# Rounding on ScalarE instead of VectorE in the first layer's attentions, with other slots for 28 steps

## The edit

The rounding of the input rows and of the heads leaves VectorE's program and goes into ScalarE's, as two activations each (scale and add the constant; subtract it). A two-column tile holds the constant and its negative, and new semaphores tie the two engines. Besides, 28 steps of a batch get other slots. A negative slot is a step done before the batch's first scores, for a batch ahead. CROSS_SCORES is written otherwise but holds the same slots 44 to 59.

```diff
-        OWN_SCORES, CROSS_SCORES, OWN_KEYS, CROSS_KEYS = 0, ((44, 4), (48, 12)), 11, ((67, 4), (75, 12))
-        LOAD_ROWS, ROW_SCALES, ROUND_ROWS, TURN_ROWS, COPY_ROWS, MAKE_QK, SCALE_QK, MAKE_V, COPY_V, TURN_QK, COPY_QK = -29, -27, -22, -19, -18, -16, -16, -15, -13, -11, -11
-        SPLIT_SELF, STACK_FIRST, STACK_SECOND, STACK_THIRD = -11, -9, -8, -8
-        OWN_TWO, TURN_OWN_MAXIMA, OWN_ROWS, OWN_VALUES, COPY_OUT, TURN_OUT, OWN_HEADS, HEAD_SCALES, ROUND_HEADS = 3, 5, 6, 15, 17, 19, 21, 24, 24
-        TURN_HEADS, COPY_HEADS, MAKE_O, OWN_SUM, ROOT_A, OWN_END = 26, 26, 28, 28, 29, 29
-        LOAD_CONTEXT, MAKE_CROSS_K, ROTATE_K, SPLIT_KEYS, STACK_KEYS = 6, 14, 16, 17, 23
-        MAKE_CROSS_Q, ROTATE_Q, SPLIT_QUERIES, STACK_QUERIES = 31, 31, 33, 38
-        MAKE_CROSS_V, COPY_CROSS_V, CROSS_TWO, TURN_CROSS_MAXIMA, CROSS_ROWS = 59, 59, 59, 61, 61
-        CROSS_VALUES = (73, 82, 86, 88)
-        COPY_CROSS_OUT, CROSS_RECIPS, LAY_RECIPS, SPREAD_SUMS, CROSS_HEADS, MAKE_Y, CROSS_SUM, ROOT_X, CROSS_END = 88, 92, 93, 97, 97, 100, 100, 102, 106
-        STORE_ROWS, TURN_X2, COPY_X2, MAKE_LOGITS, KEEP_LOGITS = 107, 108, 108, 110, 113
+        OWN_SCORES, CROSS_SCORES, OWN_KEYS, CROSS_KEYS = 0, ((44, 16),), 11, ((67, 4), (75, 12))
+        LOAD_ROWS, ROW_SCALES, ROUND_ROWS, TURN_ROWS, COPY_ROWS, MAKE_QK, SCALE_QK, MAKE_V, COPY_V, TURN_QK, COPY_QK = -31, -26, -22, -18, -18, -16, -16, -14, -14, -12, -12
+        SPLIT_SELF, STACK_FIRST, STACK_SECOND, STACK_THIRD = -11, -10, -8, -6
+        OWN_TWO, TURN_OWN_MAXIMA, OWN_ROWS, OWN_VALUES, COPY_OUT, TURN_OUT, OWN_HEADS, HEAD_SCALES, ROUND_HEADS = 3, 6, 7, 16, 16, 19, 19, 22, 23
+        TURN_HEADS, COPY_HEADS, MAKE_O, OWN_SUM, ROOT_A, OWN_END = 26, 26, 27, 27, 28, 28
+        LOAD_CONTEXT, MAKE_CROSS_K, ROTATE_K, SPLIT_KEYS, STACK_KEYS = 6, 15, 16, 19, 28
+        MAKE_CROSS_Q, ROTATE_Q, SPLIT_QUERIES, STACK_QUERIES = 30, 33, 36, 44
+        MAKE_CROSS_V, COPY_CROSS_V, CROSS_TWO, TURN_CROSS_MAXIMA, CROSS_ROWS = 58, 60, 60, 61, 61
+        CROSS_VALUES = (74, 82, 84, 88)
+        COPY_CROSS_OUT, CROSS_RECIPS, LAY_RECIPS, SPREAD_SUMS, CROSS_HEADS, MAKE_Y, CROSS_SUM, ROOT_X, CROSS_END = 88, 94, 94, 98, 98, 100, 100, 103, 103
+        STORE_ROWS, TURN_X2, COPY_X2, MAKE_LOGITS, KEEP_LOGITS = 115, 109, 111, 113, 115
...
+            def round_rows_of(b):
+                if b == 0:
+                    act.wait_ge(shift_made, 1)
+                else:
+                    act.wait_ge(xq_turned, b)
+                act.wait_ge(scales_made, b + 1)
+                act.activation(whole[:, :], x0[b % 3][:, :], ACT.Identity, scale=qs[:, 2:3], bias=shift[:, 0:1]).then_inc(whole_made, 1)
+                act.wait_ge(whole_made, b + 1)
+                act.activation(xq[:, :], whole[:, :], ACT.Identity, bias=shift[:, 1:2]).then_inc(xq_made, 1)
+
+            def round_heads(b):
+                if b >= 1:
+                    act.wait_ge(oq_turned, b)
+                act.wait_ge(qo_made, b + 1)
+                act.activation(whole_o[:, :], heads_a[:, :], ACT.Identity, scale=qo[:, 2:3], bias=shift[:, 0:1]).then_inc(whole_o_made, 1)
+                act.wait_ge(whole_o_made, b + 1)
+                act.activation(oq[:, :], whole_o[:, :], ACT.Identity, bias=shift[:, 1:2]).then_inc(oq_made, 1)
...
             def row_scales_of(b):
                 dve.wait_ge(x0_loaded[b % 3], 16 * (b // 3 + 1))
                 if b >= 1:
+                    dve.wait_ge(whole_made, b)
                     dve.wait_ge(qk_copied, 2 * b)
...
-            def round_rows_of(b):
-                if b >= 1:
-                    dve.wait_ge(xq_turned, b)
-                dve.drain()
-                round_rows(dve, x0[b % 3][:, :], qs, whole[:, :], xq[:, :]).then_inc(xq_made, 1)
...
-            def round_heads(b):
-                if b >= 1:
-                    dve.wait_ge(oq_turned, b)
-                dve.drain()
-                round_rows(dve, heads_a[:, :], qo, whole_o[:, :], oq[:, :]).then_inc(oq_made, 1)
```

More of the change, by code:

```diff
@@ L598, in first_layer_attentions @@
         stats_a, stats_x = sb("stats_a", [P, 10]), sb("stats_x", [P, 10])
+        shift = sb("shift", [P, 2])
         x2_t = sb("x2_t", [P, KT, P])
@@ L606, in first_layer_attentions @@
             [sem(f"{n}_{u}") for u in range(3)] for n in ("x0_loaded", "kv_loaded", "stack_q_arrived", "stack_k_arrived", "maxrows_x_arrived"))
-        scales_made = sem("scales_made")
+        scales_made, whole_made, shift_made = sem("scales_made"), sem("whole_made"), sem("shift_made")
+        whole_o_made, qo_made = sem("whole_o_made"), sem("qo_made")
         xq_made, xq_turned, xq_copied = sem("xq_made"), sem("xq_turned"), sem("xq_copied")
@@ L1016, in _ @@
                     copy_out(b)
+                if (b := slots.batch_at(s, ROUND_HEADS)) is not None:
+                    round_heads(b)
                 if (b := slots.batch_at(s, COPY_HEADS)) is not None:
@@ L1020, in _ @@
                     copy_x2(b)
+                if (b := slots.batch_at(s, ROUND_ROWS)) is not None:
+                    round_rows_of(b)
                 if (b := slots.batch_at(s, COPY_ROWS)) is not None:
@@ L1122, in head_scales @@
                 row_scales(dve, heads_a[:, :], qo)
-                dve.tensor_scalar(qo[:, 3:4], t["mw4"][:, 3:4], qo[:, 0:1], None, ALU.mult)
-            def round_heads(b):
-                if b >= 1:
-                    dve.wait_ge(oq_turned, b)
-                dve.drain()
-                round_rows(dve, heads_a[:, :], qo, whole_o[:, :], oq[:, :]).then_inc(oq_made, 1)
+                dve.tensor_scalar(qo[:, 3:4], t["mw4"][:, 3:4], qo[:, 0:1], None, ALU.mult).then_inc(qo_made, 1)
             def own_sum(b):
@@ L1174, in keep_logits @@
                 dve.tensor_tensor(t["logits"][:, b, :], small_bank[:, 0:NE], t["bg"][:, :], ALU.add).then_inc(logits_kept, 1)
+            dve.memset(shift[:, 0:1], ROUND)
+            dve.memset(shift[:, 1:2], -ROUND).then_inc(shift_made, 1)
             for two in (two_a, two_x):
@@ L1198, in _ @@
                     head_scales(b)
-                if (b := slots.batch_at(s, ROUND_HEADS)) is not None:
-                    round_heads(b)
                 if (b := slots.batch_at(s, OWN_SUM)) is not None:
@@ L1216, in _ @@
                     row_scales_of(b)
-                if (b := slots.batch_at(s, ROUND_ROWS)) is not None:
-                    round_rows_of(b)
 def load_expert(queue, d, t, e):
```

## The program it belongs to

```python
def _bitlinear(x, w):              # ternary weights, 8-bit activations per row
    sw = 1.0 / jnp.clip(jnp.mean(jnp.abs(w)), 1e-05, None)
    wq = jnp.clip(jnp.round(w * sw), -1.0, 1.0) / sw
    sx = 127.0 / jnp.clip(jnp.max(jnp.abs(x), axis=-1, keepdims=True), 1e-05, None)
    xq = jnp.clip(jnp.round(x * sx), -128.0, 127.0) / sx
    return jnp.einsum('bse,oe->bso', xq, wq)

# causal self attention, 16 heads of 16: q, k, v = _bitlinear(x, w_q / w_k / w_v)
out = softmax(where(causal, q @ k.T / 4, -1e30)) @ v
x = layernorm(x + _bitlinear(out, w_o))
# cross attention over channels: 16 heads of 8 channels, 256 x 256 scores, rotary q and k
x = layernorm(x + wo @ (softmax(where(mask, q @ k.T / sqrt(8), -1e4)) @ v) + bo)
# then experts, and the second layer
```

## Where the time went without the edit

| | before |
|---|---|
| median of three runs | 1531.58 us (1531.34 to 1536.09) |
| the profiled execution's own time | 1540.8 us |
| its span | 1539.0 us |
| TensorE (PE) busy | 1311.3 us, 85% |
| VectorE (DVE) busy | 1002.6 us, 65% |
| ScalarE (ACT) busy | 642.2 us, 42% |
| GpSimd (POOL) busy | 458.8 us, 30% |
| mean granted TensorE clock | 0.922 |

### One profiled run, no edit

One profiled execution on the slowest core, in us unless ns is written; L12 is line 12 of the kernel. 1 busy time (PEld: TensorE's weight loads), 2 busy tenths in 40 slices (PEclk: granted clock), 3 DMA queues, 4 the chain that ended last, 5 costly groups with the idle time before them and its releaser, 6 DMA issues. The chain is left out here.

```text
span 1539.0 us, 29834 instructions
## 1 busy us (share of the span) xinstructions
PE 1311.3 (85%) x9313; PEld 890.4 (58%) x9313; DVE 1002.6 (65%) x3430; ACT 642.2 (42%) x1429; POOL 458.8 (30%) x619
## 2 busy tenths in 40 slices
PE   3568999999999945999999955788899975899997
PEld 1345666666665523666666633456666643788886
DVE  6468888888888543333333333688888752778886
ACT  2124555555554521322222323366666542443331
POOL 2243443433432003411111014666655320101100
PEclk8668999999999965999999986799999996899999
DMA  3343443443433135611111114965455321200000
GB/s 102 63 78 55 79 78 62 86 69 69 85 59 47 19 122 202 206 35 35 35 35 35 28 39 98 175 132 130 120 124 119 90 62 26 73 1 15 15 1 28
DMA packets 165946, 112.78 MB, mean 73 GB/s; under 512 B 32786, under 2 KB 155922, under 8 KB 165664
## 3 DMA queue, kind: packets, MB, share of 16 engines
q1 hardware_dynamic: 146816, 96.63, 28.4%
q0 software_dynamic: 3408, 9.31, 2.5%
q10 hardware_dynamic: 15568, 4.93, 1.5%
HBM read 46.48 MB, written 12.45 MB: 38 GB/s over the span
## 5 line engine op out<-in xcount | busy, mean ns | idle before, releaser
L931 ACT ACTIVATE first_probs<-pair 128x512 f32<-128x512 f32 x320 | 188.9, 598 | 159.7 <-PE pair L446 155.3
L1095 DVE CUSTOM_DVE_ANT_0 first_masked<-bank,kept_mask_q 128x256 bf16<-128x256 f32 x512 | 189.5, 416 | 18.7 <-PE bank L431 18.2
L431 PE MATMUL bank<-kept_stack_cross 96*128 96x256 bf16 x768 | 151.8, 281 | 18.5 <-DVE first_negmax_x L1095 9.7
L446 PE MATMUL pair<-kept_stack_cross 98*128 98x256 bf16 x768 | 148.4, 275 | 2.1 <-ACT second_probs L1983 1.9
L1499 PE MATMUL pair<-kept_w,experts_hidden_t 128*128 x312 | 141.8, 598 | 0.0
L1983 ACT ACTIVATE second_probs<-pair 128x512 f32<-128x512 f32 x192 | 111.9, 596 | 71.1 <-PE pair L446 68.8
L1541 ACT ACTIVATE experts_hidden_t<-bank,kept_b 128x128 f32<-128x128 f32 x156 | 44.8, 369 | 166.6 <-PE bank L1472 166.5
L431 PEld LDWEIGHTS bank<-kept_stack_cross 96*128 96x128 bf16 x768 | 65.7, 100 | 69.2 <-issue 23.2
L1448 POOL DMA_INDIRECT experts_expert_rows<-x_mid,kept_row_of x39 | 37.2, 955 | 213.6 <-PE bank L1464 186.3
L439 PE MATMUL pair<-kept_mask_t,kept_ident 128*128 128x512 bf16 x256 | 98.2, 383 | 1.2 <-ACT first_probs L931 1.2
L446 PEld LDWEIGHTS pair<-kept_stack_cross 98*128 98x128 bf16 x768 | 73.9, 99 | 42.2 <-ACT second_probs L1983 4.3
(11 more groups left out here) (459 smaller groups left out, 3156.4 us busy)
## 6 DMA issues: line engine op xcount, KB each, us to landing
kept_stack_self<-first_parts_a SPq DMA_DIRECT2D x128, 64.0 KB, 3.2
kept_w<-in_L_ffn_W SPq DMA_DIRECT2D x8, 1024.0 KB, 8.5
kept_stack_self<-second_parts_a SPq DMA_DIRECT2D x128, 64.0 KB, 3.7
kept_stack_cross<-first_parts_x_k SPq DMA_DIRECT2D x96, 64.0 KB
kept_stack_cross<-first_parts_x_q SPq DMA_DIRECT2D x96, 64.0 KB
kept_stack_cross<-second_parts_x_k SPq DMA_DIRECT2D x96, 64.0 KB
kept_stack_cross<-second_parts_x_q SPq DMA_DIRECT2D x96, 64.0 KB
expert_out<-experts_expert_done SPq DMA_DIRECT2D x39, 128.0 KB, 1.7
```

Of the source, the lines that this page charges most:

```text
L431: mm = pe.matmul(out, q, k, start=mask is None, stop=True, skip_group_check=True)
L446: mm = pe.matmul(out, k, q, start=mask is None, stop=True, skip_group_check=True)
L931: act.activation(probs[i % RING][:, :], key_bank[i % 2][:, :], ACT.Exp, scale=att.scale).then_inc(probs_made, 1)
L1095: ins = dve.tensor_tensor_reduce(masked[(2 * i + a) % 16][:, :], score_bank[i % 2][:, a * D:(a + 1) * D], t["mask_q"][:, a, :], -1.0, 3.0e ...
```

## Forecast, written ahead of the run

TensorE was taken to bound the loop, with 0.9 to 1.1 us idle per 27.7 us batch: 0.65 us won less 0.2 given back, 0.45 x 15 batches, gives 7 us, so 1525 us, range 1515 to 1537.

## Measured

About level: a run takes 0.41% less time than it did.

The kernel after takes 1532.37 us (median of 20 runs, 1527.0 to 1536.31), against 1538.3 us for the kernel before in 20 runs (1531.34 to 1543.74), the three of the start included: ratio 0.9959, 95% interval 0.9948 to 0.9969. That is 0.41% faster, 6.3 us by the ratio (the two medians differ by 5.9). Two of the three runs of before that the prediction started from, 1531.34 and 1531.58 us, are the lowest of the twenty. The change is also larger than its title says: the diff gives 42 entries of the slot table another slot, not 28.

The account below looks back on a forecast made before the run.

Parts of the forecast that it names:

- 0.45 us per batch: In the loop: 0.65 us per batch won from TensorE's waits less about 0.2 given back; times 15 batches, 7 us.
- A wait removed is time won: In the loop: 7 of the 10.7 us that TensorE waits in 300 us go, making each batch 0.65 us shorter.
- TensorE's three largest waits: In 300 us of loop: 3.8 us for the cross sum, 3.6 for scaled Q and K, 3.3 for row maxima.
- Neither sum is itself on the path: Per batch, VectorE's 1.3 us less and ScalarE's 1.6 us more work don't count themselves; where TensorE waits does.
- 1.3 us per batch: Work leaving VectorE: two operations of 0.35 and 0.29 us at the heads and two like them at the rows.
- give-back: In ScalarE's queue: an exponential stands behind two roundings, costing about 0.2 us per batch.
- The four activations: The roundings' new work on ScalarE: about 0.4 us each, 1.6 us per batch, leaving ScalarE some 17 of 27.7 us.
- The way to the other side: Strongest way to a slower kernel: 0.6 us more TensorE idle time per batch gives 1541 us; slower by over 0.3%: 0.18.
- VectorE's bunches: On VectorE: reciprocals and row scales share one slot, cross sum and split of the maxima another; part of the slower case.
- The start-up and the drain unchanged: Outside the loop: start-up and drain, bound by latency, were taken as unchanged.

## Review

### Why the direction was right and the forecast wrong

**The cause of the outcome.** The kernel got 0.41% faster because the time of one batch in the loop fell from 28.19 to 27.89 us, and it fell because two parts met that each lose alone. Moving the roundings to ScalarE with the old slots gave 1589.3 us, ratio 1.035. The new slots with the roundings left on VectorE gave 1547.5 us, ratio 1.009. Together they gave 1532.4 us, ratio 0.996. Within the new slots the move is worth 1.3% (0.9959 / 1.0088 = 0.987; the batch 29.41 to 27.89 us), as it takes 1.6 us of VectorE's work off each batch, for which TensorE waits there (256.7 us busy in 300 at 29.41 us per batch are 25.2 us, 253.3 at 27.89 are 23.5; TensorE's wait for VectorE's cross sum fell from 10.3 to 1.2 us in 300). What the new slots are needed for is above all to part the heads' scales on VectorE from their rounding on ScalarE: with both put back into slot 24 the kernel took 1567.6 us, ScalarE waiting 2.1 us per batch; and with them parted in the old table (and the turning of the heads moved along) the loss of the move shrank from 3.5% to 0.55%. The last step, from 0.55% slower to 0.41% faster (28.38 to 27.89 us per batch), is not traced to a cause: it lies in other entries of the table, or in the slot that this last run takes from the way between turning the heads and the output projection, where TensorE waits 7.2 us in 300. Making V one slot later is not enough for it: in the kernel before that changes nothing.

**The size.** The forecast was 7 us less; 6.3 us less was measured. The forecast time of 1525 us was too low all the same, since it started from 1531.58 us, and the kernel before measured 1538.3 us over 20 runs. Held against that, 1525 us would be a gain of 0.87%, twice the measured 0.41%. The base was the weak number: three runs of a kernel whose runs span 12 us carry less than the 7 us that were forecast. The size of the gain was near in part by luck, too: 0.45 us per batch was forecast and 0.30 measured, and the loop gained 4.8 us in the profiles, not 7. (The batch was also read as 27.7 us, from a stretch a little short of one; it takes 28.19. The sum does not hang on it.)

**A wait removed is time won: this step failed.** The prediction summed TensorE's three largest waits in 300 us of the loop, for the cross attention's sum on VectorE, for the scaled Q and K on ScalarE and for VectorE's row maxima, expected 7 us of the 10.7 to go, and took that as 0.65 us less per batch. All three did fall, from 3.8, 3.6 and 3.3 us to 1.2, nothing and nothing: 9.5 us, or 0.9 us per batch, where the batch fell by 0.30. But with V made two slots after Q and K in the kernel before and nothing else changed, the wait of 3.6 us vanished and the time stayed (ratio 0.9994, 0.9981 to 1.0007): TensorE waited 5.1 us for VectorE's rounded heads one step on. And in the kernel after, the listed waits still sum to 10.2 us (10.9 before), 8.7 of them new, at the product of the cross attention's queries. So the waits do not add up to the gain, and that the sum came near the measured total does not bear it out: it left out the new wait and the drain's 2.1 us, and it took for prices what are places where the engines meet.

**"Neither sum is itself on the path" (of VectorE's and ScalarE's work): wrong for VectorE in the new slots.** There, 1.6 us less work for VectorE made the batch 1.5 us shorter. In the old slots it is not shown: with the roundings moved and the heads' scales and rounding parted, VectorE fell from 88% to 83% of the loop, and the batch stayed at 28.38 us against 28.19, with TensorE waiting 7.2 us in 300 for the turned heads at the output projection instead. What moved off VectorE was mis-sized as well: 1.3 us per batch was taken from the heads' operations of 0.35 and 0.29 us, but the same two take 0.54 and 0.45 us at the input rows, 1.6 us in all.

**ScalarE: the lengths were short, the sum nearly right, and the give-back was another.** The four activations were priced at 0.4 us each, after one that reads an accumulator bank and has no per-partition operands. They take 0.59 and 0.51 us, 2.2 us per batch laid end to end; but they overlap their neighbours, and ScalarE's busy time grew by 1.8 us per batch, where 1.6 was forecast. The 0.2 us expected behind the exponentials is in none of TensorE's listed waits. The new wait of 0.8 us per batch, for ScalarE's copy of Q and K before the product of the cross attention's queries, is not the roundings' price: with the new slots and the roundings left on VectorE, TensorE waits there 7.6 us in 300, and 8.7 with both. It comes from the table, which puts that copy behind another copy and a transfer's issue. Nor is it time to be had: with that product one slot later it vanished, and the kernel took 1559.0 us, 1.8% more than after (1.0139 / 0.9959). The product no longer filled the 5.2 us in which the self attention's maxima travel to their stack (0.6 us per batch), and TensorE's granted clock fell to 0.94 or 0.95 in half of the batches (some 1.0 us more on average).

**The way to the other side.** The prediction named it: heads rounded one slot behind their scales, ScalarE standing still with exponentials behind it. With scales and rounding in the same slot it happens, for 2 us per batch, in either table. One slot apart it still happens in the old table, for 0.6 us per batch. In the new table it does not, by a small margin: in the batch looked at, the scales end at 256.95 us and ScalarE is free to round at 257.24 us. Its other half, VectorE's bunches, shows too, but only while VectorE still rounds: TensorE then waits 10.3 us in 300 for the cross sum, and 1.2 with the roundings gone. So the same change that brought the one danger took away the other.

**"The start-up and the drain unchanged":** the drain grew from 37.2 to 39.3 us. With the new slots and VectorE's roundings it took 37.9 us, with the old slots and ScalarE's 37.1 us; with both and one or two entries of the table changed, 39.0 and 39.3 us. So it takes both. Which step makes it was not tried. A start-up change could not be told from the 2 us by which profiles differ.

### What to carry to other kernels

Moving a step from one in-order queue to another turns an order that was free into a wait: before the move, look for the step that feeds it, and leave room between them, since whatever stands behind it in the new queue waits too. One slot was enough here in one table and not quite in the other. Here the same move cost 3.5% or gave 1.3% by the slots around it, so it must be judged with its slots, not by the busy times of the two engines.

In a loop where two engines hold each other up, a listed wait is the place where slack runs out, not a price: change one number that should remove it and see whether the batch gets shorter before summing waits. And a wait that lies within the time of a transfer can be free, as here, while work moved out of that time is not. Before putting a new wait down to the part of a change that one has in mind, look whether it is there without that part.

### What the runs showed of the hardware that was not expected

A stall of TensorE can cost more than its length. With the roundings moved in the old slots, TensorE stood 3.58 us, and then ran at about half its clock. Busy times of PE, PEld, DVE, ACT and POOL, the granted clock, and the DMA share and rate, from within the stall on:

```profile
254.00:256.60 2.60, 0.00 (x0) 0.00 (x0) 1.13 (x8) 1.87 (x5) 0.00 (x0) 0.97 0.00 0
256.60:258.00 1.40, 1.39 (x6) 0.87 (x7) 0.31 (x1) 0.45 (x1) 0.00 (x0) 0.50 0.00 0
258.00:260.00 2.00, 2.00 (x19) 0.63 (x17) 0.79 (x5) 0.74 (x2) 0.00 (x0) 0.53 0.05 11
260.00:262.00 2.00, 1.94 (x23) 1.27 (x24) 1.33 (x6) 1.22 (x3) 0.00 (x0) 1.00 0.52 93
```

The granted clock is 0.97 over the stall, close to the full 2.4 GHz, is 0.50 (1.2 GHz) right after it, and is back at 1.00 from 260 us. A score product that takes 0.38 us elsewhere takes 0.63 us there. Over 150 to 450 us that kernel's mean clock is 0.93, where the kernels before and after have 1.00; it is a part of why the batch grew by 4.1 us where TensorE's wait was 3.3.

The length of the stall alone does not tell whether the clock falls. With the cross attention's queries one slot later, TensorE stood 1.79 us up to 246.60 us, and the granted clock was 0.50 from 248 to 250 us; one batch later it stood 1.76 us up to 276.74 us, and the clock stayed at 1.00. The first of these batches took 30.38 us and the second 28.48. What decided between them was not found.

The same rounding took VectorE 353 and 295 ns at the heads, but 539 and 448 ns (medians) at the input rows, with one of 1166 ns, for tiles of the same shape. What lengthens it there was not tried.
